# Experts of a vision tower: centring and variance of two chunks in 64x64 quarters, one paired bias, and centring moved to ScalarE's table visit

## What was changed

For centring and variance the two chunks of a couple are handled together: four 64x64 matmuls, one in each quarter of the array, write two PSUM banks. For the second chunk the two images come out in swapped halves; for the centred values the copy to SBUF swaps them back, in two pieces of 64 partitions, and for the variances the second set of quarters does. ScalarE squares straight from PSUM, both chunks after the second gelu of a couple, and takes one logarithm of both. The transposed weights lie in 64 rows instead of 32, so that the biases of both chunks are two matmuls on different rows into two banks. The two banks of centring are also used by logits and transpose. Centring is done one couple earlier, at the end of a couple's eight steps, with the bias of the next couple behind it; transpose, logits and variance follow later in the steps than before. The load of the next chunks is issued ahead of the weights' round trip.

```diff
-        comb_t = [sb(f"comb_t{k}", [4 * NE, CK]) for k in range(2)]
+        comb_t = [sb(f"comb_t{k}", [64, CK]) for k in range(2)]
...
             with sp.Fori(0, PAIRS) as p:
                 for j in range(COUPLES):
-                    spread(p * COUPLES + (j + 1), (j + 1) % 2, p * 2 + ((j + 1) // 2 + 1))
                     for c in (2 * j, 2 * j + 1):
                         sp.wait_ge(S["res"], unit("res", p * NCK + c, 1))
                         sp.dma_start(hx[c][:, :], h2_d[p + 2, :, CK * c:CK * c + CK]).then_inc(hx_in[c // 2], 16)
+                    spread(p * COUPLES + (j + 1), (j + 1) % 2, p * 2 + ((j + 1) // 2 + 1))
...
         @block.tensor
         def _(pe):
...
+            def halves(a):
+                return slice(64 * a, 64 * a + 64)
+            def centre(j, loads, cpl):
+                pe.wait_ge(hx_in[j], 32 * loads)
+                pe.wait_ge(S["ln"], couple("ln", cpl - 1, 1))
+                pe.sem_inc(S["v_free"], 1)
+                for a in range(2):
+                    for u in range(2):
+                        mm = nc.tensor.matmul(ps[halves((a + u) % 2), BV + u, 0:CK], w("cen")[halves(a), halves(a)],
+                                              hx[2 * j + u][halves(a), :], start=True, stop=True)
+                mm.then_inc(S["c_mm"], 1)
+            def variance(cpl):
+                pe.wait_ge(S["cen"], couple("cen", cpl, 3))
+                pe.wait_ge(S["shift"], couple("shift", cpl - 1, 1))
+                pe.wait_ge(S["comb_t"], couple("comb_t", cpl - 2, 1))
+                pe.wait_ge(S["sq"], couple("sq", cpl, 2))
+                pe.sem_inc(S["v_free"], 1)
+                for a in range(2):
+                    for u in range(2):
+                        mm = nc.tensor.matmul(ps[halves((a + u) % 2), BV + u, 0:CK], w("avg")[halves(a), halves(a)],
+                                              sq[u][halves(a), :], start=True, stop=True)
+                mm.then_inc(S["v_mm"], 1)
             def logits(m, k, cpl):
                 pe.wait_ge(S["xn"], unit("xn", m, 2))
...
+                pe.wait_ge(S["cen"], couple("cen", cpl + 1, 3))
+                pe.wait_ge(S["sq"], couple("sq", cpl + 1, 1))
                 for u in range(2):
                     for t in range(NTT):
                         at = NE * (4 * t + 2 * u)
...
+                        mm = nc.tensor.matmul(ps[0:TT, BV, at:at + 2 * NE], xn[k + u][:, TT * t:TT * t + TT],
                                               w("router"), start=True, stop=True)
                 mm.then_inc(S["lg_mm"], 1)
...
+            def turn(cpl):
+                pe.wait_ge(S["cen"], couple("cen", cpl + 2, 3))
+                pe.wait_ge(S["sq"], couple("sq", cpl + 2, 2))
                 pe.wait_ge(S["route"], couple("route", cpl, ROUTE))
+                pe.sem_inc(S["v_free"], 1)
                 for t in range(NTT):
...
+                    mm = nc.tensor.transpose(ps[0:64, BV + 1, TT * t:TT * t + TT],
+                                             comb[:, 2 * t:2 * t + 2, :].rearrange("p a b -> p (a b)"), w("ident"))
                 mm.then_inc(S["tr_mm"], 1)
+            def bias(n, b, cpl):
+                pe.wait_ge(S["comb_t"], couple("comb_t", cpl, 1))
+                pe.wait_ge(S["o_done"], unit("o_done", n, 0))
+                for u in range(2):
+                    rows = slice(32 * u, 32 * u + 32)
+                    nc.tensor.matmul(ps[:, BO + u, 0:CK], w("eb2")[rows, :], comb_t[b][rows, :],
+                                     start=True, stop=False)
             def first(n, j, s):
...
+                    mm = nc.tensor.matmul(ps[64 * im:64 * im + 64, BO + u, 0:CK], w3("ew2", 4)[:, q, :],
                                           scaled[s % 4][:, im, :], start=False, stop=(q == NQE - 1))
                 mm.then_inc(S["l2_mm"], 1)
             pe.wait_ge(ready, 1)
...
+            centre(2, 1, 2)
+            turn(0)
+            logits(2, 2, 1)
+            variance(2)
+            centre(3, 1, 3)
+            bias(0, 0, 0)
             first(0, 0, 0)
...
+                    for s in range(1, STEPS):
+                        first(n, j, s + 2)
+                        second(n, s - 1)
+                        if s == 2:
+                            turn(c + 1)
+                        if s == 3:
                             logits(n + 4, (2 * j + 4) % NCK, c + 2)
...
+                        if s == 5:
+                            variance(c + 3)
+                    second(n, STEPS - 1)
+                    centre(j, i + 2, c + 4)
+                    bias(n + 2, (j + 1) % 2, c + 1)
                     first(n, j, STEPS + 2)
...
         @block.scalar
         def _(act):
...
-            def keep_variance(m, cpl):
...
-            def log_variance(m, cpl):
+            def squares(cpl):
+                for u in range(2):
+                    act.wait_ge(S["v_mm"], couple("v_mm", cpl - 1, 1))
+                    act.wait_ge(S["cen"], couple("cen", cpl, (1, 3)[u]))
+                    nc.scalar.activation(sq[u][:, :], ps[:, BV + u, 0:CK], ACT.Square).then_inc(S["sq"], 1)
+            def log_variance(cpl):
                 act.wait_ge(S["rs"], couple("rs", cpl, 0))
...
+                act.wait_ge(S["v_mm"], couple("v_mm", cpl, 1))
+                nc.scalar.activation(lnv[:, :, :], ps[:, BV:BV + 2, 0:CK], ACT.Ln, bias=v_eps).then_inc(S["ln"], 1)
             def norm(m, cpl):
                 act.wait_ge(S["xn"], unit("xn", m, 0))
...
+                act.wait_ge(S["ln"], couple("ln", cpl, 1))
                 nc.scalar.activation(rs[:, :, :], lnv[:, :, :], ACT.Exp, scale=-0.5).then_inc(S["rs"], 1)
...
                     n = i * NCK + 2 * j
                     for s in range(STEPS):
                         gelu(n, s)
...
+                        if s == 1:
+                            squares(c + 3)
                     nc.scalar.preload_act_table_set("natural_log_exp_and_others")
+                    log_variance(c + 3)
                     exponent(c + 2)
...
                     norm(n + 6, c + 3)
             gelu(UNITS, 0)
...
+            def keep_centred(cpl, par):
+                dve.wait_ge(S["xn"], unit("xn", cpl * 2 - 4, 2))
+                dve.wait_ge(S["c_mm"], couple("c_mm", cpl, 1))
+                v.tensor_copy(cen[2 * par][:, :], ps[:, BV, 0:CK]).then_inc(S["cen"], 1)
+                for a in range(2):
+                    v.tensor_copy(cen[2 * par + 1][64 * a:64 * a + 64, :], ps[64 - 64 * a:128 - 64 * a, BV + 1, 0:CK])\
+                        .then_inc(S["cen"], 1)
             def shift(cpl):
...
                 dve.wait_ge(cb_out[b], 16 * writes)
                 dve.wait_ge(S["tr_mm"], couple("tr_mm", cpl, 1))
...
+                nc.vector.tensor_copy(comb_t[b][:, :], ps[0:64, BV + 1, 0:CK]).then_inc(S["comb_t"], 1)
             def finish(n, k, stores):
                 dve.wait_ge(o_out[k % 2], 16 * stores)
                 dve.wait_ge(S["res"], unit("res", n, 1))
                 dve.wait_ge(S["l2_mm"], unit("l2_mm", n, NQE))
...
             with dve.Fori(0, PAIRS) as i:
                 for j in range(COUPLES):
                     c = i * COUPLES + j
                     n = i * NCK + 2 * j
...
+                    for g in range(1, STEPS):
+                        scale(n, g, j % 2, i * 2 + (j // 2 + 1))
+                        if g == 3:
                             spread(c + 1, (j + 1) % 2, i * 2 + ((j + 1) // 2 + 1))
...
+                        if g == 4:
                             shift(c + 2)
...
+                            choose(c + 2, 0)
+                        if g == 5:
                             finish(n, 2 * j, i * COUPLES + (j + 1))
...
+                            choose(c + 2, 1)
+                        if g == 6:
+                            choose(c + 2, 2)
+                            choose(c + 2, 3)
+                        if g == 7:
+                            choose(c + 2, 4)
+                    finish(n + 1, 2 * j + 1, i * COUPLES + (j + 1))
+                    keep_centred(c + 4, j % 2)
                     route(c + 2)
                     scale(n, STEPS, (j + 1) % 2, i * 2 + ((j + 1) // 2 + 1))
...
```

More of the change, by code:

```diff
@@ L51 @@
     ("ysel", 128, 2 * D - DB), ("mask8", 128, DB), ("wout", 128, 2 * D),
-    ("router", 128, 2 * NE), ("ew1", 128, 4 * 128), ("eb1", 128, 4), ("ew2", 128, 4 * D), ("eb2", 32, 4 * D),
+    ("router", 128, 2 * NE), ("ew1", 128, 4 * 128), ("eb1", 128, 4), ("ew2", 128, 4 * D), ("eb2", 64, 2 * D),
     ("rank", TT, NTT * 4 * NE), ("ident", TT, TT),
@@ L72, in vit_tower @@
         dts_d = nc.dram_tensor("dts_d", (2, 128, 2 * TP), F32, kind="Internal").ap()
-        comb_d = nc.dram_tensor("comb_d", (2, 4 * NE, CK), F32, kind="Internal").ap()
+        comb_d = nc.dram_tensor("comb_d", (2, 64, CK), F32, kind="Internal").ap()
         h2_d = nc.dram_tensor("h2_d", (PAIRS + 2, 128, L), F32, kind="Internal").ap()
@@ L1110, in experts @@
         cen = [sb(f"cene{k}", [128, CK]) for k in range(4)]
```

(129 more changed lines are left out.)

## What the kernel has to compute

```python
def _layernorm(x, axis=-1, eps=1e-05):
    m = jnp.mean(x, axis=axis, keepdims=True)
    v = jnp.var(x, axis=axis, keepdims=True)
    return (x - m) / jnp.sqrt(v + eps)
...
            logits = tokens.astype(jnp.float32) @ router_w.astype(jnp.float32).T
            probs = jax.nn.softmax(logits, axis=-1)
            rw, re = jax.lax.top_k(probs, TOP_K)
            if TOP_K > 1:
                rw = rw / jnp.maximum(rw.sum(-1, keepdims=True), 1e-12)
...
            out = tokens
            for e in range(E):
                h = jax.nn.gelu(tokens @ w1[e] + b1[e], approximate=False)
                y = h @ w2[e] + b2[e]
                out = out + combine[:, e:e + 1] * y
...
    h = h + _L0_ffn_ref(_layernorm(h, axis=-1), ...)
```

## The kernel as it stood

| What | Value |
|---|---|
| Median of 3 runs | 2069.95 us (2062.34 to 2072.84) |
| Profiled execution: its time, its span | 2053.56 us, 2051.8 us |
| Expert stage in the span | from about 1475 us to the end |
| TensorE busy, 1490 to 2042 us | 501.09 of 552 us, granted clock 0.97 |
| VectorE busy there | 349.41 us |
| ScalarE busy there | 334.79 us |
| One gelu (L1355), 128x588 | 745 ns |
| One scaling (L1477), 128x588 | 774 ns |
| One ACT table load | 1283 ns |

### One profiled run, no edit

How to read it: one execution, slowest core, us unless ns; L and a number is a source line. 1 busy time by engine, 2 the same in 40 slices (tenths; PEclk the granted TensorE clock), 3 DMA queues, 4 the chain that set the end, 5 groups by cost and what they waited for, 6 DMA issues and landing times. The chain is left out here.

```text
span 2051.8 us, 28840 instructions
## 1 busy us (share of the span) xinstructions
PE 1556.5 (76%) x7185; PEld 583.6 (28%) x7185; DVE 1441.3 (70%) x2196; ACT 1369.7 (67%) x1812; POOL 1014.3 (49%) x696
## 2 busy tenths in 40 slices
PE   6777337777777777777777767774899899889988
PEld 3333112222222222222222222222333334334333
DVE  2444128889889898898989898881566666666666
ACT  3666448777787778777877787771556666566556
POOL 2221237768877787767867787672212211221121
PEclk9999758999998998888988899996899999999999
DMA  4221169999999999999999999992454455445445
GB/s 145 86 78 55 47 153 212 235 254 240 248 249 242 247 245 254 231 249 238 244 237 249 238 253 236 247 237 69 164 169 160 153 175 177 143 157 179 163 147 170
DMA packets 131389, 393.67 MB, mean 192 GB/s; under 512 B 18656, under 2 KB 47872, under 8 KB 131072
## 3 DMA queue, kind: packets, MB, share of 16 engines
q10 hardware_dynamic: 37440, 209.28, 43.1%
q1 hardware_dynamic: 93888, 183.81, 30.5%
HBM read 329.26 MB, written 43.23 MB: 182 GB/s over the span
## 5 line engine op out<-in xcount | busy, mean ns | idle before, releaser
L718 POOL TENSOR_TENSOR cps<-dap,bcs 128x785 f32<-128x785 f32 x256 | 474.4, 1858 | 226.6 <-ACT dap L897 221.1
L814 PE MATMUL ps<-chs,wsb 128*64 128x512 f32 (+1 forms) x1024 | 456.1, 574 | 69.2 <-ACT yall L962 68.8
L1067 DVE TENSOR_TENSOR_SCAN ps<-dap,ps 128x786 f32<-128x786 f32 x256 | 458.8, 1792 | 59.5 <-ACT dap L894 59.3
L820 PE MATMUL ps<-cps,wdel 128*64 128x512 f32 (+1 forms) x1040 | 461.8, 573 | 2.7 <-ACT yall L962 2.7
L894 ACT ACTIVATE dap<-dts,aneg 128x786 f32<-128x786 f32 x257 | 242.8, 945 | 118.7 <-DMA dts<-dts_d 97.9
L1047 DVE TENSOR_TENSOR ps<-ps,bcs 128x786 f32<-128x786 f32 x257 | 247.7, 964 | 83.7 <-PE ps L751 82.3
L1202 POOL TENSOR_TENSOR xn<-cene,rse 128x294 f32<-128x294 f32 x68 | 50.4, 763 | 512.5 <-ACT rse L1344 512.5
L751 PE MATMUL ps<-stack,selbc 96*128 96x512 bf16 (+1 forms) x516 | 143.0, 360 | 203.1 <-DVE chs L1082 193.4
L1355 ACT ACTIVATE hid<-ps,wsb 128x588 f32<-128x588 f32 x257 | 188.3, 745 | 139.0 <-PE ps L1268 138.5
L897 ACT ACTIVATE dap<-dts,aneg 128x786 f32<-128x786 f32 x257 | 241.0, 938 | 53.4 <-POOL cps L718 53.4
L1082 DVE TENSOR_TENSOR chs<-ps,bcs 128x785 f32<-128x785 f32 x256 | 247.3, 966 | 0.0
(11 more groups left out here) (172 smaller groups left out, 2421.5 us busy)
## 6 DMA issues: line engine op xcount, KB each, us to landing
dts<-dts_d ACTq DMA_DIRECT2D x260, 786.0 KB, 11.1
cb<-comb_d SPq DMA_DIRECT2D x264, 294.0 KB, 5.2
stack<-parts SPq DMA_DIRECT2D x204, 98.2 KB, 10.3
dts_d<-dtsb SPq DMA_DIRECT2D x17, 786.0 KB, 11.0
hx<-h_d SPq DMA_DIRECT2D x72, 147.0 KB, 4.9
h_d<-osb SPq DMA_DIRECT2D x102, 98.0 KB, 14.2
xin<-x_dram SPq DMA_DIRECT2D x16, 588.0 KB, 5.4
out_dram<-oute SPq DMA_DIRECT2D x64, 147.0 KB, 2.4
```

The lines of the kernel that those rows point to most:

```text
L718: tt(cp[t % 8][:, :], dap[k][:, 1, 0:TC], bcs[par][:, d, 1, 0:TC], ALU.mult)\
L814: return nc.tensor.matmul(ps[0:64, BY + a, 0:size], lhs, ch[t % 2][:, at:at + size], start=(t % NJ == 0), stop=(t % NJ == NJ - 1))
L820: return nc.tensor.matmul(ps[64:128, BY + a, 0:size], wdel[t // QJ % 2][:, 64 * j:64 * j + 64], cp[t % 8][:, at:at + size], start=(j == 0) ...
L1067: nc.vector.tensor_tensor_scan(x, dap[k][:, 0, :], x, 0.0, ALU.mult, ALU.add)\
```

## A guess before measuring

TensorE's nearly back-to-back work was taken to set the expert stage's 17.80 us per couple. Per couple 2.07 - 0.3 + 1.35 - 1.25 = 1.87 us, times 32 is 60 us: forecast 2010 us, between 1978 and 2045.

## On the chip

The edit saved 3.1% of the run time.

| | Before | Changed |
|---|---|---|
| Median | 2067.7 us (2062.34 to 2072.84) | 1997.16 us (1995.16 to 2005.76) |
| Ratio of the times | | 0.9692, 95% interval 0.966 to 0.9724 |
| Span of the profiled execution | 2051.8 us | 1993.4 us |
| TensorE busy over the span | 1556.5 us | 1492.2 us |
| VectorE busy over the span | 1441.3 us | 1449.3 us |

The kernel is 3.1% faster; the median fell by 70.5 us and the span of the two profiled executions by 58.4 us. ScalarE loads the table for the logarithm once per couple, so the first and the last of these 32 loads bound 31 couples. The summary of the line of that load, of the kernel before and then of the changed one, gives the starts of both.

What follows compares the result with a forecast made beforehand.

Steps and rivals of the forecast that it cites:

- Six array slots become three: Expert stage, TensorE: overlapping quarters and paired bias cut centring, variance and bias from six slots to three per couple, 2.07 us less.
- the 0.3 us: Estimated deduction per couple on TensorE in the expert stage, for additional weight loads and the bank semaphores.
- The old wait closes: TensorE's 1.35 us wait per couple for the first gelu after ScalarE's table visit should close, with centring and bias there.
- A new wait opens: TensorE stands 1.25 us per couple before a second layer: VectorE's copies, routing and scaling take 3.4 us against 2.1 us.
- per couple, times 32: Expert stage: a saving of 1.87 us per couple, times 32 couples, gives 60 us.
- The way to a slower kernel: Quarters run one after another at 0.69 us each; 2.1 us more per couple, about 2136 us; chance of slower 0.07.

## Review

### Why the prediction was right, and where its sum was off

**The outcome and its main cause.** 1997.16 us lies inside the forecast range of 1978 to 2045 us, 13 us below the forecast of 2010. The kernel became faster because TensorE, which works almost without a break in the expert stage, has 2.33 us less work in each of 32 couples: 14.12 us busy instead of 16.45. An undisturbed couple fell from 17.80 to 15.49 us; 32 times 2.31 us is 74 us. In the two profiled executions the expert stage is 68.7 us shorter.

**Six array slots become three: right, but for other shares.** The prediction gave 2.07 us for quarters that overlap and a paired bias, and took 0.3 us off for additional weight loads and bank semaphores. No row of the trace stood for the 0.3 us, and it was mis-sized: four quarters with their loads take 0.66 to 0.72 us, no more than the 0.69 us of one full matmul before. The Trainium skill's page "TensorEngine Tiling (Array Packing)", section "Key Properties", says that tiles work independently and load weights and multiply in parallel; the trace agrees, with 0.66 to 0.72 us for four. What the quarters themselves are worth is smaller than two full slots: with full matmuls put back, everything else as changed, TensorE was busy for 15.04 us and a couple took 16.40 us instead of 15.49, so the quarters take 0.91 us off a couple. The kernel then took 2035.91 us.

**What the prediction left out: neighbours of one form.** Of the 2.33 us, the quarters explain 0.91 us. The bias of two chunks takes one slot of 0.70 us instead of two of 0.69, which is 0.68 us. The remaining 0.7 us is mostly the order: two full centrings side by side take 1.19 us, where apart they took 0.69 each, and so do two variances, which makes 0.38 us; two second layers side by side take 1.15 us (1712.96 to 1714.11) instead of twice 0.65, two first layers 1.33 to 1.41 us instead of 0.70 and 0.77. The sum of these is some 1.3 us, of the 1.42 that the quarters leave. These shares are read from the trace; no run puts the bias or the order back alone. The Trainium skill's page "TensorEngine Tiling (Array Packing)", section "Key Properties", says that a change of the tiling mode drains TensorE; the shorter time of neighbours in one mode agrees with that, though no run here changes the modes alone.

**The old wait closes: right.** The prediction let the 1.35 us for the first gelu behind the table visit go, because centring and bias now stand there. With the first layer put back ahead of both, the wait for the gelu was there again with 1.28 us, and the kernel took 2131.35 us. The shorter table visit, 4.14 us instead of 4.44 from the table load to the gelu, was not what closed it.

**A new wait opens: right, with its size.** The prediction gave 1.25 us behind VectorE's copies, routing and scaling; it is 1.38 us. With the two scalings put ahead of the routing the wait fell to 0.34 us and the kernel to 1965.88 us. The change thus gave back in this wait what it saved in the old one, some 1.4 us per couple.

**The step that failed: "per couple, times 32".** The couples in which the loops turn were taken for ordinary ones, although the trace of the kernel before had seven more waits of TensorE there, 11.9 us in all. Counted from one table load to the next, the seven of them took 150.35 us before and 145.97 after, a gain of 0.6 us each and not 2.3; the couples behind four of them are also longer, by 0.6 to 1.3 us. That is 7 x 2.31 - 4.4 + 3.9, about 16 us of the 74. VectorE stands still when its loop turns, for 2.81 to 3.11 us before and 2.56 to 3.19 us after. In one such turn before, TensorE lost 1.83 us by it; after the change the turn falls behind the new wait, directly ahead of the second scaling of a couple, and in one turn TensorE loses 2.11 us on top of 1.39. Most of the 16 us is not this wait. Behind it TensorE's granted clock is at half of full speed for a while, in the mean 0.74 over 22.26 us of such a couple, where 0.85 was the lowest before. The slower matmuls add 11.5 us more to TensorE's busy time than before the change in these couples and those behind them, the waits some 4 us.

With VectorE's loop twice as long, three couples were long and not seven. That saved 22 us in the stage, of which nine other couples at a lower clock gave back 14; the kernel took 1974.77 us, and in the profiled executions 11 us of its gain stand ahead of the stage, in instructions that both kernels share. Why VectorE stands still is shown in part: in each of the seven turns of the kernel before, of the seven of the changed one and of the three with the longer loop a packet of a DMA queue of the kind "instruction" came while it stood still, and with four turns fewer that queue moved 39 packets instead of 51. The Trainium skill's page "Runtime: NRT & Kernel Launch", section "Instruction fetch mechanics", says that a taken branch to instructions that are not at hand stalls its engine until they are fetched. That fits the packets; but the trace does not name the engine that the queue serves, and no run takes the fetch away alone.

**Errors that met.** An undisturbed couple gained 2.31 us where 1.87 was forecast, 14 us more over 31 couples. The turns gave about 16 us back. The preparation of the first couples ahead of the loop, which the sum left out, took 45.8 us instead of 58.3 (52.4 with the full matmuls put back). So 31 x 2.31 - 16 + 12.5 + 0.4 gives the stage's gain, some 69 us. The median fell by 70.5 us where 60 was forecast; that the sum came so close is in part luck.

**The way to a slower kernel** that the prediction named, quarters one after another at 0.69 us each, did not come: a set of four takes no longer than one.

**Not run apart:** the earlier loads of the chunks and the biases' pairing. TensorE waited for a chunk once in the stage, 7.1 us at its start, and in no ordinary couple; it waited as long there before.

### What to carry to other kernels

Where TensorE works back to back, count the slots that it holds and their neighbours: 64-wide block matrices in four quarters cost one slot, and equal forms side by side cost less than the same forms apart. When independent work is moved into an idle stretch, look at once at what hangs behind that work on the engine that reads it, since the wait may only move, and put there first what the next matmul needs. And price the turn of a loop by itself: here VectorE's standing still for some 3 us made a turn 3.7 us dearer than an ordinary couple while TensorE had more work queued, and 5.9 us, with the couple behind it, when it fell just behind another wait.

### What the runs showed of the hardware

TensorE's granted clock fell behind short waits. In the kernel with the first layer put back ahead, a wait of 2.00 us per couple came with a mean clock of 0.83 and matmuls of 1.25 and 1.35 us instead of 0.72 and 0.77: the lower of the two levels, 1.2 GHz. With VectorE's longer loop nine couples whose only wait was 1.35 to 1.38 us went at a mean clock of 0.90 and took 17.1 us, where others of the same kernel, with the same wait, kept 1.00 and 15.5 us. So the price of a wait was more than its length: in the first of these kernels waits longer by 1.9 us made a couple longer by 4.9 us (20.43 against 15.49).
